# Causal self attention of 256 queries, done by blocks of 128x128

## The chip, the cores and the metric

The kernel runs on all 8 cores of one Trainium2 chip, each core with its own two of the 16 batches; the cores exchange nothing. The metric is the device time of the slowest core in microseconds (us). Engines are named as the profile does: PE (TensorE, its weight loads apart as PEld), DVE (VectorE), ACT (ScalarE), POOL (GpSimd), SP (SyncE, which only issues transfers). PE writes its results to eight banks of 128x512 fp32 (PSUM), from which DVE and ACT read.

## The reference

A batch `x` of 256 rows x 128 passes through four layers that hold five attentions: self, cross, self (causal), cross, cross (with a key mask), then a linear attention. Cross attention reads a context of 1601 rows x 128. All have 16 heads of 8 dimensions:

```
logits = einsum('bhqd,bhkd->bhqk', q, k) / sqrt(8)
logits = where(mask, logits, -1e9)          # third attention: key <= query
w      = softmax(logits, axis=-1)
out    = einsum('bhqk,bhkd->bhqd', w, v)
```

Around them stand the projections, residual additions, layer norms and, after two of the cross attentions, a feed forward block of 512. The change touches the third attention alone: 256 queries against 256 keys, of which query n may see keys 0 to n.

## The kernel before, in words

A job is one attention of one batch, `Job(p, b)`, p = 0 to 4; `p == CAUSAL` (2) is the third. Heads go in pairs (8 pairs, one head in each half `a` of PE's rows) and quads (4 quads of 4 heads). A quad passes through these tasks:

- `mx` (PE, L1150): the scores of one pair with queries down the partitions, to get each query's maximum. In self attention one bank holds 2 x 256 columns: queries 0-127 and 128-255 (index i) against all 256 keys. For the causal job the mask is written first, by a product of an identity with the tile `causal_q` over all 512 columns (L1181), and the scores are added onto it. DVE reduces each bank (L1463) into `neg_max`; in cross attention it goes by chunks of 512 keys into `part_max` (L1460, and L1454 for the last 65 keys), then L1470 joins them.
- `nm` (POOL, L1672): `neg_max` is split into three bf16 parts, by four small instructions.
- `mt` (PE L1195, ACT L1302): the parts are transposed and copied as extra rows into the queries, so that the next scores come out with the maximum subtracted.
- `st` (PE L1086, ACT L1283): the scores again, now with keys down the partitions, two key tiles x two heads in two banks; the causal mask comes first again (L1080, `causal_k`). ACT takes the exponential of 128x1024 at once into `probs`.
- `pv` (PE, L1104): `probs` times the values, accumulated in `out_bank`; `qc` copies the sums out (ACT, L1297).

Before these tasks a job's queries are made: `tT` (transpose, L1223), `qproj`, `qsplit` (DVE, L1474, L1477, L1479) and `qr` (24 products with `pick_q`, L1126). For a cross job the context's keys are projected (`kproj`, L1142), and POOL splits them into three bf16 parts (`ksplit`: L966, L971, L968) and sends them through memory to their place in `kx`. After the attention come `tsu`, `op` and a layer norm: on DVE L1536 to L1554, with two small steps on POOL between. For the linear attention of the last layer POOL makes `phi` from the context (`phik1`, L1712) once it is loaded.

The order of all work is computed when the kernel is built. `make_plan` (L364) runs a small model of the engines: `stages` (L161) gives each task's assumed time on each engine, `urgency` (L283) a rank (lower goes first among tasks ready within 0.32 us), with `U_MX` the rank of `mx`. Its result fixes each engine's order of instructions; on the chip each engine follows its order and waits on semaphores. So a changed number in `stages` or `URGENCY` can move instructions everywhere behind it. The two batches' jobs are woven into each other: while one batch is in its causal job, the other is in a cross job.

## Time and profile before

| | |
|---|---|
| median of 3 runs | 699.74 us (696.85 to 700.59) |
| profiled execution | 694.78 us |
| its span, slowest core (core 6) | 692.8 us |
| the other cores | 682.5 to 689.2 us |
| PE busy | 594.6 us, 86% |
| DVE busy | 532.2 us, 77% |
| ACT busy | 477.5 us, 69% |
| POOL busy | 165.4 us, 24% |

Between the profiled execution and its span lie 2.0 us. PE's busy time counts matmuls that overlap in its pipeline, so a duration in a row is longer than the step from one matmul to the next; steps are read from the start times. A value in square brackets at a row's end is how long the engine was idle before it, and who ended that. Rows of a stretch ("220.00:225.00") give its length, then busy time and count for PE, PEld, DVE, ACT and POOL, then the granted PE clock as a share of full speed (1.00 is 2.4 GHz, 0.50 is 1.2 GHz), the transfer engines' share and GB/s.

### The profile page before, as it was taken

Reading aid. Unit: us, or ns where it says so; the run is one execution under the profiler, and the core shown is the slowest. Engines: PE = TensorE matmul, PEld = TensorE weight load, DVE = VectorE, ACT = ScalarE, POOL = GpSimd, SP = SyncE. Lnnn points to the kernel's source line nnn. Section 1 sums busy time; section 2 is a strip of 40 time slices with the busy share of each in tenths; the row PEclk is TensorE's granted clock in tenths of the full one; section 3 lists DMA queues with packets and bytes.
Section 4 is the critical chain, followed back from the end, with each engine's and each line's share of the span. In section 5 each row is a group of like instructions: output and inputs, shape, how many; then the busy total and the mean of one; then the engine's idle time right before and its main releaser. Section 6 shows DMA issues by size and latency. Waiting matters only on the chain. (4 is left out here: it accounts for less than half of the span.)

```text
span 692.8 us, 16288 instructions; the slowest of 8 cores (682.5 to 692.8 us)
## 1 busy us (share of the span) xinstructions
PE 594.6 (86%) x6305; PEld 278.8 (40%) x6316; DVE 532.2 (77%) x1006; ACT 477.5 (69%) x639; POOL 165.4 (24%) x343
## 2 busy tenths in 40 slices
PE   3978759999895999889999898999999899988971
PEld 2644424333351533434453343543345333433431
DVE  5687386998869567788777969769997799899604
ACT  2669416787784577767766687778878578688780
POOL 4546201063417010101101046255011200311001
PEclk8999866999998899989999999999999999999995
DMA  5245989100458100008300103394039100100000
GB/s 109 79 145 72 147 293 124 22 2 2 145 105 169 40 22 2 1 2 112 80 2 1 49 2 131 116 137 151 2 48 129 26 2 1 50 1 9 2 1 8
DMA packets 12566, 44.04 MB, mean 64 GB/s; under 512 B 1206, under 2 KB 6328, under 8 KB 12362
## 3 DMA queue, kind: packets, MB, share of 16 engines
q0 software_dynamic: 5440, 29.84, 22.7%
q1 hardware_dynamic: 6764, 12.23, 6.5%
q8 instruction: 51, 0.84, 0.5%
q10 hardware_dynamic: 288, 0.95, 0.4%
q14 instruction: 23, 0.19, 0.1%
HBM read 27.67 MB, written 15.04 MB: 62 GB/s over the span
## 5 line engine op out<-in xcount | busy, mean ns | idle before, releaser
L1460 DVE TENSOR_REDUCE part_max<-work 128x1 f32<-128x512 f32 x576 | 358.8, 683 | 53.7 <-PE work L1167 50.2
L1283 ACT ACTIVATE probs<-work 128x1024 f32<-128x1024 f32 (+1 forms) x344 | 338.1, 1026 | 84.8 <-PE work L1086 73.7
L1104 PE MATMUL out_bank<-probs,vx 128*9 128x256 f32 (+1 forms) x2752 | 187.1, 387 | 1.2 <-ACT probs L1283 0.6
L1167 PE MATMUL work<-kx,qx 51*128 51x512 bf16 (+4 forms) x896 | 165.7, 337 | 12.1 <-issue 4.1
L1086 PE MATMUL work<-qx,kx 51*128 51x256 bf16 (+3 forms) x1376 | 131.6, 277 | 26.6 <-ACT probs L1283 12.8
L1086 PEld LDWEIGHTS work<-qx,kx 51*128 51x128 bf16 (+3 forms) x1376 | 55.9, 96 | 96.7 <-issue 32.7
L1167 PEld LDWEIGHTS work<-kx,qx 51*128 51x128 bf16 (+1 forms) x896 | 47.3, 94 | 117.1 <-issue 68.8
L1104 PEld LDWEIGHTS out_bank<-probs,vx 128*9 128x9 f32 (+1 forms) x2752 | 58.5, 91 | 77.1 <-issue 37.5
L1685 POOL CAST max_part<-neg_max 128x8 bf16<-128x8 f32 x40 | 7.9, 197 | 292.2 <-DVE neg_max L1470 226.5
L1302 ACT CAST qx<-work 3x512 bf16<-3x512 f32 x80 | 45.7, 571 | 14.4 <-PE work L1195 13.2
L1463 DVE TENSOR_REDUCE neg_max<-work 128x2 f32<-128x512 f32 x64 | 41.1, 688 | 13.2 <-PE work L1167 7.9
L1126 PE MATMUL work<-q_part,pick_q 128*128 128x256 bf16 x240 | 35.9, 317 | 11.8 <-DVE q_part L1479 10.8
L1338 ACT ACTIVATE qx<-work,ones_q 128x512 bf16<-128x512 f32 x40 | 27.5, 687 | 21.3 <-PE work L1126 18.8
L1699 POOL TENSOR_SCALAR var_eps<-mean_var 128x2 f32<-128x2 f32 x16 | 3.5, 221 | 152.6 <-DVE mean_var L1540 152.6
L1126 PEld LDWEIGHTS work<-q_part,pick_q 128*128 128x128 bf16 x240 | 26.3, 113 | 21.7 <-issue 13.5
L966 POOL TENSOR_TENSOR k_full<-k_full,k_part 128x400 f32<-128x400 f32 (+1 forms) x24 | 22.9, 955 | 22.5 <-ACT k_part L1363 22.2
L1454 DVE TENSOR_REDUCE part_max<-work 128x4 f32<-128x260 f32 x48 | 18.2, 423 | 11.0 <-PE work L1167 11.0
L1488 DVE TENSOR_SCALAR kx<-work,ones_k 128x512 bf16<-128x512 f32 x16 | 12.0, 750 | 12.2 <-PE work L1126 10.2
L968 POOL TENSOR_TENSOR k_part<-k_full,k_part 128x400 bf16<-128x400 f32 (+1 forms) x24 | 21.2, 891 | 0.2
L1511 DVE RECIPROCAL recip<-work 128x16 f32<-128x16 f32 x20 | 5.0, 250 | 20.9 <-PE work L1202 20.7
L1195 PE MATMUL work<-ident_bf,max_part 128*3 128x128 bf16 x320 | 15.6, 218 | 3.6 <-issue 2.4
L1297 ACT COPY quad_out<-out_bank 128x256 f32<-128x256 f32 x28 | 10.5, 375 | 10.1 <-PE out_bank L1104 9.5
(143 smaller groups left out, 535.4 us busy)
## 6 DMA issues: line engine op xcount, KB each, us to landing
kx<-k_parts POOLq DMA_DIRECT2D x12, 1200.8 KB, 19.0
k_parts<-k_part POOLq DMA_DIRECT2D x6, 1200.8 KB, 7.2
k_parts<-k_part POOLq DMA_DIRECT2D x6, 800.5 KB, 4.4
ctx_n<-in_ctxT_dram SPq DMA_DIRECT2D x5, 800.5 KB, 6.7
k_parts<-k_part POOLq DMA_DIRECT2D x6, 400.2 KB, 4.6
w_rest<-in_w_rest_dram SPq DMA_DIRECT2D x2, 930.0 KB, 14.2
phi<-in_mask_dram SPq DMA_DIRECT2D x2, 800.5 KB, 8.0
ctx_n<-in_ctx_dram SPq DMA_DIRECT2D x2, 768.0 KB
```

What stands on the lines that cost most here:

```text
L966: ops.tensor_tensor(f, f, part[:, 0, :], ALU.subtract).then_inc(split.sem, 1)
L968: ops.tensor_tensor(part[:, 2, :], f, part[:, 1, :], ALU.subtract).then_inc(split.sem, 1)
L1086: last = nc.tensor.matmul(score[a][0:m, x, :], kx[k, j.b][half, pr, 128 * tl:128 * tl + m], qx[j.b][half, pr, :], start=j.p != CAUSAL, sto ...
L1104: last = nc.tensor.matmul(out_bank[HEAD_SUMS * h4:HEAD_SUMS * h4 + VW, :], vx[k, j.b][0:m, tl, 4 * quad + h4, :], probs[0:m, slot, a, pair ...
L1126: last = nc.tensor.matmul(banks[0][:, SQ * x:SQ * x + SQ], pick[:, 2 * quad + x, c, :, :], src[:, c, :], start=c == 0, stop=c == 2)
L1167: return nc.tensor.matmul(o_, qx[j.b][half, pair, 128 * i:128 * i + 128], kx[k, j.b][half, pair, at:at + n], start=j.p != CAUSAL, stop=sto ...
L1283: nc.scalar.activation(probs[0:m, n % PROB_SLOTS, :, :, :], score, ACT.Exp).then_inc(probs_ready.sem, 1)
L1302: nc.scalar.copy(qx[j.b][HALF * a:HALF * a + 3, 2 * quad:2 * quad + 2, :], bank[HALF * a:HALF * a + 3, :].rearrange("p (h n) -> p h n", h= ...
L1338: nc.scalar.activation(qx[j.b][:, 2 * quad:2 * quad + 2, :].rearrange("p h n -> p (h n)"), bank[:], ACT.Identity, bias=ones_q[:, 0:1]).the ...
L1454: nc.vector.tensor_reduce(part_max[:, slot - 2, a::2, :, MCHUNKS], s[:, 0:2 * QT * MTAIL].rearrange("q (p i n) -> q p i n", p=2, i=QT), AX ...
L1460: nc.vector.tensor_reduce(part_max[:, slot - 2, h4, i, c:c + 1], s[:], AX_X, ALU.max).then_inc(free, 1)
L1463: nc.vector.tensor_reduce(neg_max[:, slot, :, h4:h4 + 1], s[:].rearrange("q (i n) -> q i n", i=QT), AX_X, ALU.max, negate=True).then_inc(f ...
```

## The change

Only the causal job's arithmetic changes, and two kinds of numbers in the planner. The 256x256 scores are treated as four blocks of 128x128. The block above the diagonal (queries 0-127, keys 128-255) is not computed any more. The block below it is computed without a mask; the mask (now one 128x128 tile, used for both diagonal blocks) is added to the two diagonal blocks by one product of 256 columns. Each bank then holds three blocks instead of four. DVE reduces 3 x 128 columns instead of 2 x 256, into three columns of `neg_max` per head; since queries 128-255 now have two of them, a new DVE instruction per quad joins them (`ALU.min` on the negated maxima), and POOL's `nm` waits for that instead of for the reductions. ACT's exponential covers 768 columns instead of 1024, and in `pv` the second key tile multiplies 128 columns instead of 256. The order of the two halves' products within a task changes as well: both halves' first block, then both masks, then the rest. At the start POOL makes two mask tiles with one instruction each instead of two.

In the planner the causal tasks get shorter assumed times, and `U_MX` goes from 1.5 to 2, for all jobs: `mx` tasks of every self and cross job rank lower against others that are ready. Apart from the mask tiles at the start, the orders of PE, DVE, ACT and POOL are the same up to the first cross job of batch 0 and differ at many places behind it; that of SP is the same throughout.

```diff
     if name == "mx":
-        return [("pe", 0.8 if j.p == CAUSAL else MX_PE), ("dve", 1.3)]
+        return [("pe", 0.55), ("dve", 1.0)] if j.p == CAUSAL else [("pe", MX_PE), ("dve", 1.3)]
...
     if name == "nm":
-        return ([("dve", 0.25)] if cross else []) + [("pool", 1.25)]
+        return ([("dve", 0.25)] if cross else [("dve", 0.15)] if j.p == CAUSAL else []) + [("pool", 1.25)]
...
     if name == "st":
-        return [("pe", 0.7 if j.p == CAUSAL else 0.36), ("act", 0.98)]
+        return [("pe", 0.5), ("act", 0.78)] if j.p == CAUSAL else [("pe", 0.36), ("act", 0.98)]
...
-        return [("pe", 0.6 if t[3] == "tail" else 1.05)]
+        return [("pe", 0.6 if t[3] == "tail" else 0.85 if j.p == CAUSAL else 1.05)]
...
-U_MX = 1.5
+U_MX = 2
...
         part_max = sb("part_max", [128, 2, 4, QT, MCHUNKS + 1])
-        neg_max = sb("neg_max", [128, 4, QT, 4])
+        neg_max = sb("neg_max", [128, 4, QT + 1, 4])
...
                     score = [z.rearrange("p (x n) -> p x n", x=2) for z in banks]
+                    rows = ALL_ROWS if masked(j) else MASK_ROW
...
+                        blocks = [z.rearrange("p (y n) -> p y n", n=128) for z in banks]
+                        def causal_scores(a, y, tl, i, start, stop=True):
+                            half = slice(HALF * a, HALF * a + rows)
+                            return nc.tensor.matmul(blocks[a][:, y, :], kx[k, j.b][half, pair, 128 * tl:128 * tl + 128],
+                                                    qx[j.b][half, pair, 128 * i:128 * i + 128], start=start, stop=stop,
+                                                    tile_position=(HALF * a, 0))
...
-                            nc.tensor.matmul(score[a], ident_bf[:], causal_k[:], start=True, stop=False)
-                    rows = ALL_ROWS if masked(j) else MASK_ROW
-                    for x, (tl, pr) in enumerate([(TAIL, pair), (TAIL, pair + 1)] if s == "tail" else [(tl, pair) for tl in step_tiles(s)]):
+                            causal_scores(a, 1, 0, 1, True)
+                        for a in range(2):
+                            nc.tensor.matmul(blocks[a][:, 0:3:2, :], ident_bf[:], causal_k[:].unsqueeze(1).to_broadcast([128, 2, 128]),
+                                             start=True, stop=False)
+                        for a in range(2):
+                            causal_scores(a, 0, 0, 0, False, False)
+                        for a in range(2):
+                            last = causal_scores(a, 2, 1, 1, False)
+                    tiles = [(TAIL, pair), (TAIL, pair + 1)] if s == "tail" else [(tl, pair) for tl in step_tiles(s)]
+                    for x, (tl, pr) in enumerate(tiles if j.p != CAUSAL else []):
...
                             last = nc.tensor.matmul(score[a][0:m, x, :], kx[k, j.b][half, pr, 128 * tl:128 * tl + m], qx[j.b][half, pr, :],
-                                                    start=j.p != CAUSAL, stop=j.p != CAUSAL or x == 1, tile_position=(HALF * a, 0))
+                                                    start=True, stop=True, tile_position=(HALF * a, 0))
...
                             slot = step_no[made[0 if s == "tail" else pair]] % PROB_SLOTS
-                            last = nc.tensor.matmul(out_bank[HEAD_SUMS * h4:HEAD_SUMS * h4 + VW, :],
+                            seen = slice(0, SQ) if j.p != CAUSAL or x == 0 else slice(SQ // 2, SQ)
+                            last = nc.tensor.matmul(out_bank[HEAD_SUMS * h4:HEAD_SUMS * h4 + VW, seen],
...
-                                                    probs[0:m, slot, a, pair if s == "tail" else x, :],
+                                                    probs[0:m, slot, a, pair if s == "tail" else x, 0:seen.stop - seen.start],
...
                     rows = ALL_ROWS if masked(j) else MASK_ROW
-                    def max_scores(o_, pair, a, i, at, n, stop=True):
+                    def max_scores(o_, pair, a, i, at, n, start=True, stop=True):
...
                         return nc.tensor.matmul(o_, qx[j.b][half, pair, 128 * i:128 * i + 128], kx[k, j.b][half, pair, at:at + n],
-                                                start=j.p != CAUSAL, stop=stop, tile_position=(HALF * a, 0))
-                    for a in range(2):
+                                                start=start, stop=stop, tile_position=(HALF * a, 0))
+                    if j.p == CAUSAL:
+                        blocks = [z.rearrange("p (y n) -> p y n", n=128) for z in banks]
+                        for a in range(2):
+                            ring.wait_free(pe, fills[a])
+                            max_scores(blocks[a][:, 1, :], pair, a, 1, 0, 128)
+                        for a in range(2):
+                            nc.tensor.matmul(blocks[a][:, 0:3:2, :], ident_bf[:], causal_q[:].unsqueeze(1).to_broadcast([128, 2, 128]),
+                                             start=True, stop=False)
+                        for a in range(2):
+                            max_scores(blocks[a][:, 0, :], pair, a, 0, 0, 128, False, False)
+                        for a in range(2):
+                            max_scores(blocks[a][:, 2, :], pair, a, 1, 128, 128, False).then_inc(full[a], 1)
+                    for a in range(2 if j.p != CAUSAL else 0):
...
                         else:
-                            if j.p == CAUSAL:
-                                nc.tensor.matmul(banks[a][:], ident_bf[:], causal_q[:].rearrange("p i n -> p (i n)"), start=True, stop=False)
...
-                                last = max_scores(banks[a][:, i * SQ:(i + 1) * SQ], pair, a, i, 0, SQ, j.p != CAUSAL or i == QT - 1)
+                                last = max_scores(banks[a][:, i * SQ:(i + 1) * SQ], pair, a, i, 0, SQ)
...
                     score = work_banks[0:m, low:high + 1:high - low, :].rearrange("p a (x n) -> p a x n", x=2)
-                    nc.scalar.activation(probs[0:m, n % PROB_SLOTS, :, :, :], score, ACT.Exp).then_inc(probs_ready.sem, 1)
+                    prob = probs[0:m, n % PROB_SLOTS, :, :, :]
+                    if j.p == CAUSAL:
+                        score, prob = (z.rearrange("p a x n -> p a (x n)")[:, :, 0:3 * 128] for z in (score, prob))
+                    nc.scalar.activation(prob, score, ACT.Exp).then_inc(probs_ready.sem, 1)
...
                             nc.vector.tensor_reduce(part_max[:, slot - 2, h4, i, c:c + 1], s[:], AX_X, ALU.max).then_inc(free, 1)
+                        elif j.p == CAUSAL:
+                            h4 = 2 * (task[2] % 2) + a
+                            nc.vector.tensor_reduce(neg_max[:, slot, :, h4:h4 + 1], s[:, 0:3 * 128].rearrange("q (y n) -> q y n", n=128),
+                                                    AX_X, ALU.max, negate=True).then_inc(free, 1)
...
                             h4 = 2 * (task[2] % 2) + a
-                            nc.vector.tensor_reduce(neg_max[:, slot, :, h4:h4 + 1], s[:].rearrange("q (i n) -> q i n", i=QT),
+                            nc.vector.tensor_reduce(neg_max[:, slot, 0:QT, h4:h4 + 1], s[:].rearrange("q (i n) -> q i n", i=QT),
...
                     wait_quad_maxima(dve, j, quad)
-                    nc.vector.tensor_reduce(neg_max[:, slot].rearrange("q i h -> q h i"), part_max[:, slot - 2, :, :, :], AX_X, ALU.max,
+                    nc.vector.tensor_reduce(neg_max[:, slot, 0:QT].rearrange("q i h -> q h i"), part_max[:, slot - 2, :, :, :], AX_X, ALU.max,
...
+                elif name == "nm" and j.p == CAUSAL:
+                    quad = task[2]
+                    slot, old = quad_slot(j, quad)
+                    wait_quad_maxima(dve, j, quad)
+                    nc.vector.tensor_tensor(neg_max[:, slot, 1, :], neg_max[:, slot, 1, :], neg_max[:, slot, 2, :], ALU.min)\
+                        .then_inc(max_ready.sem, 1)
...
                                          pattern=[[-1, 128]], channel_multiplier=1))
-            step(nc.gpsimd.memset(causal_k[:], 0.0))
-            step(nc.gpsimd.memset(causal_q[:], 0.0))
-            for i in range(QT):
-                step(nc.gpsimd.affine_select(out=causal_k[:, i, :], in_=causal_k[:, i, :], compare_op=ALU.is_ge, fill=NEG,
-                                             base=-128 * i, pattern=[[1, SQ]], channel_multiplier=-1))
-                step(nc.gpsimd.affine_select(out=causal_q[:, i, :], in_=causal_q[:, i, :], compare_op=ALU.is_ge, fill=NEG,
-                                             base=128 * i, pattern=[[-1, SQ]], channel_multiplier=1))
+            for causal, mult in ((causal_k, 1), (causal_q, -1)):
+                step(nc.gpsimd.memset(causal[:], 0.0))
+                step(nc.gpsimd.affine_select(out=causal[:], in_=causal[:], compare_op=ALU.is_ge, fill=NEG,
+                                             base=0, pattern=[[mult, 128]], channel_multiplier=-mult))
...
                     slot, old = quad_slot(j, quad)
-                    if k == CROSS:
+                    if k == CROSS or j.p == CAUSAL:
...
                         pool.wait_ge(max_placed.sem, max_placed.at(old + (1,)))
-                    whole, rest = neg_max[:, slot], max_rest[:, slot]
+                    whole, rest = neg_max[:, slot, 0:QT], max_rest[:, slot]
```

The planner's new order shows at three places. First PE in the causal job of batch 0, where its `mx` tasks begin (`kx00`, `qx0` are this job's keys and queries; `kx11`, `qx1` those of the other batch's cross job). Before:

```order
L1181 MATMUL work<-causal_q,ident_bf 128x512
L1167 MATMUL work<-kx00,qx0 128x256 x2
L1181 MATMUL work<-causal_q,ident_bf 128x512
L1167 MATMUL work<-kx00,qx0 128x256 x2
L1086 MATMUL work<-qx1,kx11 128x256 x8
L1181 MATMUL work<-causal_q,ident_bf 128x512
L1167 MATMUL work<-kx00,qx0 128x256 x2
L1181 MATMUL work<-causal_q,ident_bf 128x512
L1167 MATMUL work<-kx00,qx0 128x256 x2
```

and of the change:

```order
L1186 MATMUL work<-kx00,qx0 128x128 x2
L1196 MATMUL work<-causal_q,ident_bf 128x2x128 x2
L1186 MATMUL work<-kx00,qx0 128x128 x4
L1161 MATMUL work<-ctx_n,w_rest 128x400
L1186 MATMUL work<-kx00,qx0 128x128 x2
L1196 MATMUL work<-causal_q,ident_bf 128x2x128 x2
L1186 MATMUL work<-kx00,qx0 128x128 x4
L1104 MATMUL work<-qx1,kx11 128x256 x8
L1186 MATMUL work<-kx00,qx0 128x128 x2
L1196 MATMUL work<-causal_q,ident_bf 128x2x128 x2
```

One `mx` task was four rows (mask and scores, for each half); it is three rows now, with 128, 256 and 2 x 128 columns for each half; a projection of the other batch's cross keys (`ctx_n,w_rest`) stands between the first two tasks.

Second POOL, from the layer norms that end the cross job of batch 0 (`var_eps0`, `rstd0`) on; `k_full1` and `k_part1` are the cross keys of batch 1's next cross job. Before:

```order
L1690 CAST max_part<-max_rest 128x8
L1692 TENSOR_TENSOR max_part<-max_rest,max_part 128x8
L1699 TENSOR_SCALAR var_eps0<-mean_var0 128x2
L1702 TENSOR_TENSOR rstd0<-var_eps0,half_neg 128x2
L966 TENSOR_TENSOR k_full1<-k_full1,k_part1 128x400
L971 CAST k_part1<-k_full1 128x400
L966 TENSOR_TENSOR k_full1<-k_full1,k_part1 128x400
L1699 TENSOR_SCALAR var_eps0<-mean_var0 128x2
L1702 TENSOR_TENSOR rstd0<-var_eps0,half_neg 128x2
L966 TENSOR_TENSOR k_full1<-k_full1,k_part1 128x400
L971 CAST k_part1<-k_full1 128x400
L968 TENSOR_TENSOR k_part1<-k_full1,k_part1 128x400
```

and of the change:

```order
L1740 TENSOR_SCALAR var_eps0<-mean_var0 128x2
L1743 TENSOR_TENSOR rstd0<-var_eps0,half_neg 128x2
L1685 DMA kx10<-k_parts10 48x8x1601 x2
L967 TENSOR_TENSOR k_full1<-k_full1,k_part1 128x400
L972 CAST k_part1<-k_full1 128x400
L969 TENSOR_TENSOR k_part1<-k_full1,k_part1 128x400
L967 TENSOR_TENSOR k_full1<-k_full1,k_part1 128x400
L1726 CAST max_part<-neg_max 128x8
L1728 TENSOR_TENSOR max_rest<-neg_max,max_part 128x8
L1731 CAST max_part<-max_rest 128x8
L1733 TENSOR_TENSOR max_part<-max_rest,max_part 128x8
L972 CAST k_part1<-k_full1 128x400
```

The split of these keys stood among the layer norms of batch 0; now it comes behind the last of them, among the `nm` tasks of the causal job (four rows, from `max_part<-neg_max` on).

Third DVE in the last layer, from the clearing of `ctx_n`, which lets the context's load for `phi` begin, to the split of batch 1's queries (`q_full`, `q_part`). Before:

```order
L1561 MEMSET ctx_n 128x13
L1549 TENSOR_SCALAR ya1<-xa1,mean_var1,rstd1 128x128 x2
L1552 TENSOR_TENSOR ya1<-ya1,rows 128x256
L1554 TENSOR_TENSOR ya1<-ya1,rows 128x256
L1460 TENSOR_REDUCE part_max<-work 128x1 x4
L1454 TENSOR_REDUCE part_max<-work 128x2x2 x2
L1470 TENSOR_REDUCE neg_max<-part_max 128x4x2
L1460 TENSOR_REDUCE part_max<-work 128x1 x4
L1526 TENSOR_TENSOR x_nat1<-work,xa1 128x256
L1530 TENSOR_TENSOR x_nat1<-x_nat1,rows 128x256
L1460 TENSOR_REDUCE part_max<-work 128x1 x6
L1474 TENSOR_TENSOR q_full<-q_full,q_part 128x256
```

and of the change:

```order
L1605 MEMSET ctx_n 128x13
L1493 TENSOR_REDUCE part_max<-work 128x1 x4
L1570 TENSOR_TENSOR x_nat1<-work,xa1 128x256
L1574 TENSOR_TENSOR x_nat1<-x_nat1,rows 128x256
L1493 TENSOR_REDUCE part_max<-work 128x1 x4
L1518 TENSOR_TENSOR q_full<-q_full,q_part 128x256
L1521 CAST q_part<-q_full 128x256
L1523 TENSOR_TENSOR q_part<-q_full,q_part 128x256
```

Between the clearing and the query split stood 14 reductions of 512 columns and a layer norm's last steps; now 8 reductions.

## Rows read from the trace of the kernel before

**Rows 1.** The page: span, and busy time of each engine.
```profile
span 692.8 us, 16288 instructions; the slowest of 8 cores (682.5 to 692.8 us)
PE 594.6 (86%) x6305; PEld 278.8 (40%) x6316; DVE 532.2 (77%) x1006; ACT 477.5 (69%) x639; POOL 165.4 (24%) x343
```

**Rows 2.** Stretches: a causal stage, the last 82 us of cross maxima.
```profile
235.00:256.00 21.00, 19.85 (x216) 8.65 (x217) 14.43 (x23) 14.52 (x18) 3.79 (x17) 1.00 0.05 21
558.00:640.00 82.00, 75.98 (x910) 31.25 (x906) 76.78 (x148) 64.05 (x76) 10.53 (x25) 1.00 0.05 13
```

**Rows 3.** Timeline, PE: one causal mx task (start us, us, what).
```profile
246.43 0.39 PE L1181 MATMUL work<-causal_q,ident_bf 128*128 128x512 bf16 x1
...
247.40 0.39 PE L1167 MATMUL work<-kx,qx 51*128 51x256 bf16 x2 [0.26 <-issue]
247.71 0.62 PE L1104 MATMUL out_bank<-probs,vx 128*9 128x256 f32 x8
```

**Rows 4.** Timeline, PE: one causal st task and what follows.
```profile
369.37 0.60 PE L1080 MATMUL work<-causal_k,ident_bf 128*128 128x512 bf16 x2
369.90 0.39 PE L1086 MATMUL work<-qx,kx 51*128 51x256 bf16 x4
370.23 0.39 PE L1181 MATMUL work<-causal_q,ident_bf 128*128 128x512 bf16 x1
```

**Rows 5.** Chain that ended last: time, share in us, engine and line.
```profile
593.69 0.24 PE work L1167 x7
...
621.76 0.98 PE out_bank L1104 x16
...
628.49 0.55 PE out_bank L1104 x8
```

**Rows 6.** Groups by line and shape, DVE: busy us, mean ns.
```profile
L1460 DVE TENSOR_REDUCE part_max<-work 128x1 f32<-128x512 f32 x576 | 358.8, 683 | 53.7 <-PE work L1167 50.2 <-POOL max_part L1685 0.4
...
L1454 DVE TENSOR_REDUCE part_max<-work 128x4 f32<-128x260 f32 x48 | 18.2, 423 | 11.0 <-PE work L1167 11.0
...
L1470 DVE TENSOR_REDUCE neg_max<-part_max 128x8 f32<-128x32 f32 x24 | 4.5, 189 | 4.6 <-DVE part_max L1454 2.7 <-issue 0.7
```

**Rows 7.** Groups by line and shape, ACT.
```profile
L1283 ACT ACTIVATE probs<-work 128x1024 f32<-128x1024 f32 x320 | 315.6, 1027 | 80.7 <-PE work L1086 71.3 <-ACT k_part L1363 1.4 <-ACT hid L1386 1.4
```

**Rows 8.** Timeline, layer norm of batch 0 ahead of the causal job.
```profile
218.47 5.18 DVE L1554 TENSOR_TENSOR ya<-ya,rows 128x256 f32<-128x256 f32 x1
218.97 0.95 POOL L966 TENSOR_TENSOR k_full<-k_full,k_part 128x401 f32<-128x401 f32 x1
...
221.64 1.73 POOL L968 TENSOR_TENSOR k_part<-k_full,k_part 128x400 bf16<-128x400 f32 x2
...
223.80 0.66 PE L1223 MATMUL work<-ident,ya 128*128 128x128 f32 x2 [6.40 <-DVE ya L1554]
```

**Rows 9.** One line: count, duration ns least/median/most, first and last start.
```profile
L1554 DVE TENSOR_TENSOR ya<-ya,rows x12: 424/424/5185, 198.9 to 690.2; 128x256 f32<-128x256 f32 x12
```

**Rows 10.** The 5 us behind that stall.
```profile
225.00:230.00 5.00, 4.99 (x17) 3.28 (x18) 2.70 (x7) 3.63 (x7) 0.00 (x0) 0.50 0.35 133
```

**Rows 11.** Timeline: 24 pick products elsewhere, then around the last query split.
```profile
287.06 2.79 PE L1126 MATMUL work<-q_part,pick_q 128*128 128x256 bf16 x24
...
525.27 0.17 DVE L1559 MEMSET ctx_n<- 128x129 f32 x1
...
540.61 4.42 POOL L1712 TENSOR_SCALAR phi<-ctx_n 128x1664 f32<-128x1664 f32 x1 [6.29 <-DMA ctx_n<-in_ctx_dram]
...
541.60 2.64 DVE L1474 TENSOR_TENSOR q_full<-q_full,q_part 128x256 f32<-128x256 f32 x1
...
545.79 4.29 PE L1126 MATMUL work<-q_part,pick_q 128*128 128x256 bf16 x24 [2.49 <-DVE q_part L1479]
```

**Rows 12.** Timeline, the start: POOL's last setup, ACT's first projection.
```profile
6.31 2.72 POOL L1623 MEMSET vx<- 128x32 f32 x4
...
11.88 0.47 ACT L1327 ACTIVATE q_full<-work,w_first 128x256 f32<-128x256 f32 x1 [5.09 <-issue]
```

6 lines of the change are left out of this document (3 added, 3 removed).

## The prediction

> **What bounds the kernel now.** The page comes first: PE is busy 86% of the span, DVE 77%, ACT 69% [rows 1]. No engine is alone at its limit, so the stretches decide. In the first causal stage (235 to 256 us) PE is busy 19.85 of 21 us at full clock, DVE 14.43 and ACT 14.52 [rows 2]: there PE sets the pace, and a matmul less is time less. From 558 to 640 us PE (75.98 of 82 us) and DVE (76.78) are both close to full [rows 2]; the causal jobs are over by then, so this stretch only starts earlier when they get shorter.
>
> Next come the holes in PE's timeline. Two of those behind the start and ahead of the end matter. At 218.47 us a DVE addition of the layer norm took 5.18 us, where 424 ns is its usual time [rows 8, 9], while POOL ran one key split after another, from the one that starts at 218.97 to the pair that ends at 223.37; PE waited 6.40 us for it [rows 8]. In the 5 us from 225 on PE was busy but at a granted clock of 0.50 [rows 10]. The same happens at 541.60, where the first step of a query split took 2.64 us beside a POOL instruction of 4.42 us; PE was idle 2.49 us, and its 24 pick products then took 4.29 us, against 2.79 us elsewhere [rows 11].
>
> **PE's work that goes.** I read steps from start to start. A causal `mx` task begins at 246.43 and what follows it at 247.71: 1.28 us, 0.32 for each of mask, scores, mask, scores [rows 3]. 512 columns at 2.4 GHz are 0.213 us, so each change between mask (all rows) and scores (row halves) costs 0.107. The two masks of an `st` task agree: 0.53 us from 369.37 to 369.90 is 2 x 0.213 + 0.107 [rows 4]; and eight narrow products in two halves (65 columns, 7 of them recorded) take 0.24 [rows 5], which also shows that weight loads don't hold such small ones up much.
>
> - `mx` after: the unmasked blocks of both halves side by side, 128 columns, 0.053 + 0.107 = 0.16; both masks, 2 x 256 columns, 0.213 + 0.107 = 0.32; two blocks for each half, 256 columns, 0.21. Sum 0.69; 16 tasks (8 pairs, 2 batches) save 16 x 0.59 = 9.4 us.
> - `st`: 370.23 - 369.37 = 0.86 before [rows 4], 0.69 after; 16 x 0.17 = 2.7 us.
> - `pv`: 16 records take 0.98 us and 8 take 0.55 [rows 5], so the second key tile is 0.43; half its columns are 0.2 less; 8 tasks, 1.6 us, taken as 1.4 since the loads stay.
>
> That is 13.5 us of PE. The bounds are 0 (another engine steps in) and 13.5. I take 11: PE is 94% busy there, and ACT, with eight exponentials close together in the new order of the first stage, has hardly less to do than PE.
>
> **DVE and ACT in these tasks.** A reduction costs 683 ns for 512 columns and 423 for 260 [rows 6], so 1.03 ns a column: 384 columns cost 551 ns, and 32 of them save 4.2 us. Eight new joins cost some 0.2 us each by the nearest row (189 ns) [rows 6], and as much again for waiting on DVE's own last reduction. DVE's sum is about zero; it lies beside PE's work. An exponential of 768 columns costs between 770 ns (in proportion) and 1027 [rows 7]; 16 of them save 0 to 4 us, off the path. Less mask setup on POOL brings nothing: POOL's setup ends at 6.31 + 2.72 = 9.03 us, and the first projection is not read by ACT before 11.88 [rows 12].
>
> **The stall at 218 us.** In the new order the split of batch 1's keys stands behind the last layer norm of batch 0. It can't run beside it, since the key projections that feed it now come behind that norm's transpose on PE. So the 5.18 us become 0.42: 4.8 us of PE's 6.40 idle go, and about 1.6 stay. The slow clock lasted from the end of the hole to about 230 us, some 6 us, of which half, 3, was lost; I take 2 back, as a hole of 1.6 us may lower it again. Together 7; the bounds are 0 (another norm or split meets POOL) and 9.5.
>
> **The stall at 541 us.** POOL's `phi` step waits for its transfer, 540.61 - 525.27 = 15.3 us behind the clearing [rows 11]. After, only eight reductions (5.5 us) and two additions (some 0.9 us) stand between the clearing and the query split, so the split is done before `phi` starts. PE's 2.49 us and the 1.5 us of slow pick products go: 4; bounds 0 and 4.
>
> **What is added.** The key split of batch 1 now runs on POOL beside the first causal stage. The new join reads two SBUF tiles, as the stalled addition did; behind it on DVE wait the next pairs' reductions, and behind those the banks that PE's next `mx` needs, so a blocked join stops PE. POOL's own `nm` steps stand behind splits in its queue as well. The bounds are 0 and 5.18 us for each of the four quads of that stage [rows 8], 20.7 in all. Nearest is one POOL instruction of 0.95 us [rows 8] a quad, as PE feeds the splits a chunk at a time: I take 4 us. The reductions themselves are no worry: 576 of them average 683 ns through all of POOL's bursts [rows 6].
>
> The Trainium skill, "SBUF — State Buffer", section "Who interferes with whom", says that a DVE instruction with two SBUF inputs contends with a GpSimd instruction that reads SBUF, that the later one is blocked until the other is done, and that `tensor_reduce` never contends; this speaks against the join. By its lock of one instruction the join waits at most one split step, 3.8 us over four quads; by the row of 5.18 us, longer than any one split step beside it, it is up to 20.7. The trace agrees on who blocks whom and not on how long.
>
> At the end, 14 exponentials instead of 13 follow the last copy of maxima on ACT, at 1.03 us each [rows 7]: 1 us. The rest of the reordering (`U_MX`) I cost at 0: from the last job's `tsu` on, DVE has 54 reductions of 512 columns instead of 52, and one `phi` step less, so the end is alike. Its bounds are -7 and +7, the size of the one stall that the order of before happened to make.
>
> **Sum**, against the profiled execution (694.78 us, of which the span is 692.8): -11 - 7 - 4 + 4 + 1 = -17, so 677.8. The median shown, 699.74, is 5 above that execution; the same -17 gives 683.
>
> **Rivals.**
>
> 1. *The stalls move instead of going.* Other layer norms or query splits meet POOL's splits, and joins are blocked. For it: the planner's numbers hold nothing of this blocking, and the order of the last two thirds is new. Against: the two largest lose their partner in the order. Then -11 + 1 and half the joins' upper bound, +10, is 0; with part of the stalls gone, -6: 694 to 700.
> 2. *PE's saving is not passed on.* ACT and the chain from `mx` over the join, POOL and `mt` to `st` set the causal stages. For it: the join lengthens that chain by some 0.4 us a quad. Against: PE at 94%. Then only the stalls count: -7 - 4 + 4 + 1 = -6: 694.
> 3. *Slower: the joins starve.* In the first causal stage DVE waits out POOL's bursts at all four quads, 20.7 us, and PE, idle in between, runs its 20 us of work there in part at the clock of 0.50, another 10. It decides from about three full bursts on. Then -11 - 4 + 20.7 + 10 - 7 + 1 = +10: 710. Against: the split comes in four chunks, each behind its own projection on PE, not in one burst.
> 4. *The order alone* (`U_MX`): mx tasks ranked later leave DVE with work for the end, 1.4 us for each pair of reductions pushed behind the last free place. For it: DVE is nearly full from 558 on. Against: the counts above. It would take the sum to -10: 690.
>
> By the rule of the skill named above, the joins cost 3.8 us and the forecast stands as it is.
>
> **Chances.** Forecast 0.60 (its own range 675 to 690), rival 1 0.14, rival 2 0.10, rival 4 0.10, rival 3 0.06. A measurement of this kernel can tell about 0.5% (3.5 us) from no change. Faster by more: the forecast, rivals 2 and 4, and half of rival 1, 0.86 in round numbers. Within 0.5%: rest of rival 1, 0.08. Slower: 0.06. The range that should hold 8 in 10 goes from 669 (all of PE's 13.5 us, 13.5 of the two stalls, no new one, and half of the reordering's -7: -31) to 696 (rivals 2 and 4 within, most of rival 1 without).
>
> **What would show it.** Right: a causal `mx` from start to start near 0.7 us and `st` near 0.7; the reductions of 384 columns near 550 ns; no DVE addition over 1 us ahead of the causal job of batch 0, and PE's hole there under 2 us; the pick products of the last split near 2.8 us. Wrong: a join of several us, or PE holes in the first causal stage; a `phi` step beside a query split; PE under 85% in the causal stages with ACT or POOL as releaser; more than a hole or two of PE over 2 us at places that had none.

## The result, and the profile after

The changed kernel takes 687.35 us (median of 4 runs, 685.66 to 691.96), 0.9875 of the kernel before (95% interval 0.9832 to 0.9919): 8.7 us faster, between 5.7 and 11.7. The ratio is that of the fast runs, and not of the two medians of this measurement (698.30 us before, in 4 runs), which lie 11 us apart. The forecast was 17 us faster, 683 us. The time lies in the range, but the sum was twice too large, and three of its terms were not merely of another size.

The page after, with the lines that answer [rows 1, 6] (the execution shown took 691.96 us):

```profile
span 689.9 us, 16431 instructions; the slowest of 8 cores (671.7 to 689.9 us)
...
PE 586.5 (85%) x6380; PEld 277.7 (40%) x6380; DVE 525.2 (76%) x1014; ACT 472.9 (69%) x639; POOL 162.4 (24%) x341
...
q8 instruction: 52, 0.85, 0.6%
...
L1496 DVE TENSOR_REDUCE neg_max<-work 128x3 f32<-128x384 f32 x32 | 16.5, 554 | 8.6 <-PE work L1186 7.5
```

By the two pages PE is busy 8 us less than before, and its idle time has grown by 5. The page before lacks 11 of 6316 matmuls (x6305 against x6316 weight loads in [rows 1]), which it counts as idle; by the medians of the eight cores the busy time falls by 8.4 us and the idle time grows by 3.8. So work went, and holes came. The new tasks do what they were meant to do. The timeline of PE (start us, us, what) shows a causal `mx` from 237.81 to 238.42, 0.61 us, and three `st` tasks one after another from 250.11 to 251.92, 0.60 us each:

```profile
237.81 0.23 PE L1186 MATMUL work<-kx,qx 51*128 51x128 bf16 x2
237.98 0.39 PE L1196 MATMUL work<-causal_q,ident_bf 128*128 128x256 bf16 x2
238.30 0.28 PE L1186 MATMUL work<-kx,qx 51*128 51x128 bf16 x4
238.42 0.38 PE L1104 MATMUL work<-qx,kx 51*128 51x256 bf16 x4
...
250.11 0.23 PE L1086 MATMUL work<-qx,kx 51*128 51x128 bf16 x2
...
251.92 0.38 PE L1186 MATMUL work<-kx,qx 51*128 51x512 bf16 x2
```

The group of the narrower exponentials on ACT (busy us, mean ns):

```profile
L1316 ACT ACTIVATE probs<-work 128x768 f32<-128x768 f32 x16 | 12.4, 810 | 4.9 <-PE work L1086 4.4 <-ACT qx L1335 0.3
```

And the line of the joins (count, ns least/median/most, first and last start):

```profile
L1514 DVE TENSOR_TENSOR neg_max<-neg_max x8: 161/162/166, 232.5 to 360.6; 128x4 f32<-128x4 f32 x8
```

The reductions take 554 ns (551 were forecast), and no join is held up: 162 ns each. POOL's key splits do run in the first causal stage, but the joins hardly meet them: of the 64 joins of the eight cores only 3 began while a POOL instruction ran, each within its last 0.1 us. So the runs don't show whether a join can be held.

Where the time went is best read from four stretches. The mark is the start of a set of 24 pick products (`qr` of a job), of which each core has ten; each number is the median over the eight cores of one profiled execution. A goes from the fourth set (near 100 us) to the fifth (before 223, after 214), B from there to the ninth (both causal stages lie in it), C to the tenth (the last query split stands at its end), D to the end of the span. In the last column is the ratio to the kernel before, with its 95% interval. The experiments stand here with the two kernels, since all are read from it:

| kernel | A | B | C | D | ratio |
|---|---|---|---|---|---|
| before | 123.4 | 231.4 | 84.7 | 147.1 | 1 |
| changed | 114.2 | 222.7 | 93.5 | 149.2 | 0.9875 (0.9832 to 0.9919) |
| e1 arithmetic, old order | 123.1 | 224.6 | 85.0 | 145.5 | 0.9871 (0.9838 to 0.9904) |
| e2 order alone | 114.2 | 231.4 | 89.4 | 149.0 | 0.9923 (0.9892 to 0.9954) |
| e3 phi behind split | 114.2 | 221.9 | 90.7 | 147.3 | 0.979 (0.9763 to 0.9817) |
| e4 code shift | 117.7 | 221.9 | 88.2 | 148.4 | 0.9994 (0.9968 to 1.002) |
| e5 old order, two waits | 121.1 | 225.4 | 83.2 | 145.5 | 0.9824 (0.9795 to 0.9854) |
| e6 phi in five | 114.1 | 221.7 | 90.8 | 147.9 | 0.9819 (0.9783 to 0.9855) |
| e7 split behind norm | 121.7 | 232.6 | 84.7 | 147.7 | 0.9952 (0.9926 to 0.9977) |
| e8 rank back | 125.2 | 220.4 | 87.1 | 151.4 | 0.9938 (0.9914 to 0.9962) |
| e9 load behind code | 114.2 | 225.7 | 86.8 | 152.1 | 0.9872 (0.9842 to 0.9902) |
| e10 both | 114.3 | 225.2 | 86.9 | 150.9 | 0.9881 (0.9845 to 0.9917) |
| e11 phi in two | 114.3 | 222.3 | 91.3 | 148.0 | 0.9832 (0.9798 to 0.9866) |
| e12 split behind keys | 118.1 | 224.8 | 83.2 | 145.9 | 0.9764 (0.9729 to 0.9799) |

Against the kernel before, the changed one is 9.2 us ahead in A and 8.7 in B, and gives back 8.8 in C and 2.1 in D; that leaves 7.0. A holds the stall at 218 us, which has gone as forecast: the addition ahead of the transpose takes 0.42 us, where [rows 8] had 5.18, and the two sets of pick products follow at full clock, 2.78 us each. Behind them stands a new hole of PE, in the middle of an `mx`, for which the trace names no engine ("issue"). Timeline of core 4:

```profile
213.73 0.42 DVE L1598 TENSOR_TENSOR ya<-ya,rows 128x256 f32<-128x256 f32 x1
...
214.99 0.44 PE L1253 MATMUL work<-ident,ya 128*128 128x128 f32 x2
...
220.38 2.78 PE L1145 MATMUL work<-q_part,pick_q 128*128 128x256 bf16 x24
...
223.13 2.78 PE L1145 MATMUL work<-k_part,pick_k 128*128 128x256 bf16 x24
...
229.49 0.23 PE L1186 MATMUL work<-kx,qx 51*128 51x128 bf16 x1 [2.88 <-issue]
```

And the stall at 541 us, which was to go, has grown. The clearing is at 522.70, the split begins at 535.28, POOL's `phi` step at 535.43; the cast between the two subtractions lasts 4.27 us beside it, PE waits 4.19, and its pick products then take 5.17 us (2.49 and 4.29 before, [rows 11]). All eight cores show it, with 2.95 to 4.19 us of PE's idle time against 1.3 to 3.6. Timeline of core 4:

```profile
522.70 0.17 DVE L1603 MEMSET ctx_n<- 128x129 f32 x1 [0.37 <-ACT vx L1348]
...
535.28 0.41 DVE L1518 TENSOR_TENSOR q_full<-q_full,q_part 128x256 f32<-128x256 f32 x1
...
535.43 4.53 POOL L1753 TENSOR_SCALAR phi<-ctx_n 128x1664 f32<-128x1664 f32 x1 [15.86 <-DMA ctx_n<-in_ctx_dram]
...
535.84 4.27 DVE L1521 CAST q_part<-q_full 128x256 bf16<-128x256 f32 x1
...
540.15 0.42 DVE L1523 TENSOR_TENSOR q_part<-q_full,q_part 128x256 bf16<-128x256 f32 x1
...
540.72 5.17 PE L1145 MATMUL work<-q_part,pick_q 128*128 128x256 bf16 x24 [4.19 <-DVE q_part L1523]
```

### The profile page after: what moved, and what is told of

The parts are those of the page before. It is cut to its first block and busy times, and to the rows that moved or that the text cites. A ratio compares the mean times of both kernels' runs of the same rounds, so it can differ in the third digit from the quotient of the medians.

```text
span 689.9 us, 16431 instructions; the slowest of 8 cores (671.7 to 689.9 us)
## 1 busy us (share of the span) xinstructions
PE 586.5 (85%) x6380; PEld 277.7 (40%) x6380; DVE 525.2 (76%) x1014; ACT 472.9 (69%) x639; POOL 162.4 (24%) x341
## 5 line engine op out<-in xcount | busy, mean ns | idle before, releaser
L1316 ACT ACTIVATE probs<-work 128x1024 f32<-128x1024 f32 (+2 forms) x344 | 333.3, 1015 | 80.5 <-PE work L1104 67.1
L1123 PE MATMUL out_bank<-probs,vx 128*9 128x256 f32 (+2 forms) x2752 | 188.7, 389 | 3.6 <-issue 2.2
L1186 PE MATMUL work<-kx,qx 51*128 51x512 bf16 (+5 forms) x928 | 163.4, 330 | 16.2 <-issue 6.3
L1104 PE MATMUL work<-qx,kx 51*128 51x256 bf16 (+3 forms) x1312 | 121.1, 277 | 25.8 <-ACT probs L1316 14.2
L1186 PEld LDWEIGHTS work<-kx,qx 51*128 51x128 bf16 (+1 forms) x928 | 47.8, 94 | 123.1 <-issue 73.9
L1104 PEld LDWEIGHTS work<-qx,kx 51*128 51x128 bf16 (+3 forms) x1312 | 52.8, 96 | 88.1 <-ACT probs L1316 36.5
L1145 PE MATMUL work<-q_part,pick_q 128*128 128x256 bf16 x240 | 34.6, 311 | 12.3 <-DVE q_part L1523 11.3
L1496 DVE TENSOR_REDUCE neg_max<-work 128x3 f32<-128x384 f32 x32 | 16.5, 554 | 8.6 <-PE work L1186 7.5
L1500 DVE TENSOR_REDUCE neg_max<-work 128x2 f32<-128x512 f32 x32 | 20.2, 685 | 3.1 <-PE work L1186 1.2
L1330 ACT COPY quad_out<-out_bank 128x256 f32<-128x256 f32 x28 | 10.5, 374 | 15.3 <-PE out_bank L1123 14.8
## 6 DMA issues: line engine op xcount, KB each, us to landing
kx<-k_parts POOLq DMA_DIRECT2D x12, 1200.8 KB, 17.6
```

What stands on the lines that cost most here:

```text
L1104: last = nc.tensor.matmul(score[a][0:m, x, :], kx[k, j.b][half, pr, 128 * tl:128 * tl + m], qx[j.b][half, pr, :], start=True, stop=True, t ...
L1123: last = nc.tensor.matmul(out_bank[HEAD_SUMS * h4:HEAD_SUMS * h4 + VW, seen], vx[k, j.b][0:m, tl, 4 * quad + h4, :], probs[0:m, slot, a, p ...
L1145: last = nc.tensor.matmul(banks[0][:, SQ * x:SQ * x + SQ], pick[:, 2 * quad + x, c, :, :], src[:, c, :], start=c == 0, stop=c == 2)
L1186: return nc.tensor.matmul(o_, qx[j.b][half, pair, 128 * i:128 * i + 128], kx[k, j.b][half, pair, at:at + n], start=start, stop=stop, tile_ ...
L1316: nc.scalar.activation(prob, score, ACT.Exp).then_inc(probs_ready.sem, 1)
L1500: nc.vector.tensor_reduce(neg_max[:, slot, 0:QT, h4:h4 + 1], s[:].rearrange("q (i n) -> q i n", i=QT), AX_X, ALU.max, negate=True).then_in ...
```

## The experiments: the change in its parts

**e1: the arithmetic in the old order.** The planner gets its old numbers, and the joins are put into DVE's order behind the reductions that they join:

```diff
-U_MX = 2
+U_MX = 1.5          # and the old stages of mx, nm, st and pv
 PLAN, ORDER, BANK_OF = make_plan()
+for _nm in [t for t in PLAN if t[0] == "nm" and t[1].p == CAUSAL]:
+    ORDER["dve"].insert(max(i for i, t in enumerate(ORDER["dve"]) if t[0] == "mx" and ...) + 1, _nm)
```

> The new block arithmetic (narrow causal score blocks, reductions of 384 columns, joins, narrower causal sums) in exactly the order of the kernel before: the old planner numbers and U_MX = 1.5, with the eight joins put right behind the reductions that they join. Theory A, the saved PE work reaches the end: in the changed kernel a causal mx runs 0.61 us from start to start against 1.28, an st 0.60 against 0.86, a pv about 0.2 less, so 16 x 0.67 + 16 x 0.26 + 8 x 0.2 = 16 us of PE go; some of it waits on ACT, so 11 to 16 us faster than before, while the stalls near 218 and 541 us stay as they were. Theory B, the saving is not passed on (ACT and the chain over the joins set the causal stages): within 4 us of the kernel before.

Measured: 0.9871, that is 9.0 us faster (6.7 to 11.3), in B 6.8 and in D 1.6. It is below theory A's 11 to 16, which the interval just reaches, and outside theory B's 4. The reason is seen in the first causal stage, from one set of pick products to the next, here on core 5 (columns: length, busy time of PE, PEld, DVE, ACT and POOL, granted clock, DMA share, GB/s). The kernel before:

```profile
220.66:278.70 58.04, 55.54 (x575) 24.38 (x573) 42.59 (x79) 42.02 (x56) 5.54 (x23) 0.98 0.02 9
```

The same stage of e1:

```profile
219.68:274.32 54.64, 49.90 (x607) 23.98 (x606) 40.80 (x83) 40.32 (x56) 5.53 (x23) 0.98 0.03 9
```

PE's busy time falls by 5.6 us, the stretch by 3.4, so PE's idle time in it grows from 2.5 us to 4.7. In the whole of B PE's busy time falls by 11.2 us (216.0 to 204.8, medians; for the kernel before without cores 0 and 6, whose profiles lack the 11 matmuls) and B by 6.8. So the 11 us that the prediction took did go from PE, and about three fifths of them are passed on.

That PE lost 11 us and not 13.5 (the prediction's upper bound) or 16 (the expectation) is in part because the durations from start to start had been read where a task ran alone. Where narrow score products of the next task follow, they begin while the last pair of the `mx` still runs, as here on PE of core 0 in the kernel before:

```profile
240.77 0.39 PE L1181 MATMUL work<-causal_q,ident_bf 128*128 128x512 bf16 x1
...
241.74 0.28 PE L1167 MATMUL work<-kx,qx 51*128 51x256 bf16 x1
241.74 0.28 PE L1086 MATMUL work<-qx,kx 51*128 51x256 bf16 x1
...
241.86 0.72 PE L1086 MATMUL work<-qx,kx 51*128 51x256 bf16 x7
```

The other task's eight products were partly paid for within the 1.28 us. What is not passed on goes into short holes that the old stage did not have, like this one on PE of core 0 in e1, for an exponential of the other batch:

```profile
242.58 0.40 PE L1106 MATMUL work<-qx,kx 51*128 51x256 bf16 x4 [0.52 <-ACT probs L1318]
```

The 1.6 us of D go with the stall at 541 us, which was to stay as it was and became small by itself: PE waits at most 0.91 us there (1.33 to 3.60 before), and the pick products take 2.78 us on seven cores (median before 4.10).

**e2: the order alone.** The new numbers in the kernel before, without the joins:

```diff
-        return [("pe", 0.8 if j.p == CAUSAL else MX_PE), ("dve", 1.3)]
+        return [("pe", 0.55), ("dve", 1.0)] if j.p == CAUSAL else [("pe", MX_PE), ("dve", 1.3)]
 ...                 # nm, st and pv likewise
-U_MX = 1.5
+U_MX = 2
+ORDER["dve"] = [t for t in ORDER["dve"] if t[0] != "nm" or t[1].p != CAUSAL]
```

> The arithmetic of the kernel before in exactly the order of the changed kernel (new planner numbers, U_MX = 2, no joins). If the order gives what the prediction said (the stall near 218 us gone, 7 us, the one near 541 us gone, 4 us), it is 11 us faster than before. By the trace of the changed kernel the stall near 541 us is larger instead (PE idle 2.9 to 4.2 us on all eight cores against 1.3 to 3.6), the last stretch is 2 us longer, and PE stops of 1.5 to 2.9 us came up near 229, 324 and 457 us: then it is within 4 us of the kernel before, on either side. If the prediction's rival of an order that costs (mx ranked later) holds, it is over 4 us slower.

Measured: 0.9923, 5.4 us faster (3.2 to 7.6), a little more than the second theory allowed and half of the first. The table has it in two pieces: A is 9.2 shorter, C 4.7 and D 1.9 longer. e1 and e2 together make 14.4; the whole change makes 8.7. The two are not independent, and the section on PE's code shows one thing that they share.

**e8: the rank back.** Of the planner's edits, only `U_MX` is undone:

```diff
-U_MX = 2
+U_MX = 1.5
```

> The changed kernel with the rank of the mx tasks back at U_MX = 1.5 (the new planner costs stay), so that the order is made anew by the costs alone. Theory A, the rank is what costs the 5 to 7 us that the new order loses behind 390 us: 4 to 7 us faster than the changed kernel. Theory B, the losses are meetings of POOL with DVE and of code packets with key loads, which any new order deals out afresh: the time lies anywhere within 6 us of the changed kernel, and its trace has such meetings at other places, among them again a layer norm or query split beside a POOL burst.

Measured: 0.9938, so 4.4 us slower than the changed kernel, not faster: theory A is wrong. The trace bears out theory B. The norm of batch 0 meets the key split again, on seven of eight cores with 6.4 us of PE's idle time; core 0's timeline has the rows of [rows 8] once more:

```profile
217.75 5.20 DVE L1598 TENSOR_TENSOR ya<-ya,rows 128x256 f32<-128x256 f32 x1
...
223.09 0.66 PE L1253 MATMUL work<-ident,ya 128*128 128x128 f32 x2 [6.42 <-DVE ya L1598]
```

So the 9 us of A hang on `U_MX` = 2, and the planner gains them without knowing it: none of its numbers speaks of the meeting.

## The experiments: the last query split

**e3: phi behind the split.** One wait on POOL ahead of the first `phi` step; no instruction is moved:

```diff
                     if b == 0:
+                        pool.wait_ge(q_split.sem, q_split.at((Job(j.p, B - 1), "part2")))
                         pool.wait_ge(k_split[CROSS].sem, ...)
```

> The changed kernel, in which POOL's first phi step also waits until the last query split is done on DVE; no instruction is moved. If the split is held up by the phi step beside it: the split's cast, 4.27 us before, takes about 0.3 and its subtractions 0.42; PE's hole ahead of the pick products falls from 4.19 to about 1.0 us, the pick products run at full clock (2.8 us instead of 5.2), and the kernel is 4 to 6 us faster than the changed one. If PE waits there for something else (the projection, ACT), the hole stays and the time is the same within 1.5 us.

Measured: 0.979, some 6 us faster than the changed kernel, as expected. On core 0 the split takes its 1.3 us, PE waits 0.21, the products take 2.78, and `phi` starts 0.2 us behind the split's end (timeline):

```profile
528.46 0.41 DVE L1518 TENSOR_TENSOR q_full<-q_full,q_part 128x256 f32<-128x256 f32 x1
...
529.92 2.78 PE L1145 MATMUL work<-q_part,pick_q 128*128 128x256 bf16 x24 [0.21 <-DVE q_part L1523]
...
529.96 4.42 POOL L1753 TENSOR_SCALAR phi<-ctx_n 128x1664 f32<-128x1664 f32 x1 [17.20 <-DVE q_part L1523]
```

PE's wait is 0.21 on all eight cores. The table gives 2.8 of the gain to C and 1.9 to D, which begins with those products. In the old order the same wait is worth less: C falls by 1.8 from e1 to e5, D not at all. So the change did not take 4 us from this stall, it added about 3. That compares with e1, where the stall is small already; against the kernel before the rows give some 2.5: the medians of the eight cores go from 1.83 to 3.26 for PE's wait and from 4.10 to 5.22 for the products.

**e6 and e11: phi in five pieces, and in two.** How long is DVE held? The step of 1664 columns is cut into instructions that follow one another on POOL:

```diff
+                    if b == 0:
+                        for at in (0, 3, 6, 9):         # e11: one of 7 tiles, then the rest
+                            nc.gpsimd.tensor_scalar(phi[:, at:at + 3], ctx_n[:, at:at + 3, 0:D], 0.0, None, ALU.min)
+                    rest = slice(12 if b == 0 else 0, 13)
-                    nc.gpsimd.tensor_scalar(phi[:], ctx_n[:, :, 0:D], ...)
+                    nc.gpsimd.tensor_scalar(phi[:, rest], ctx_n[:, rest, 0:D], ...)
```

> The changed kernel with POOL's first phi step cut into five instructions (four of 384 columns, one of 128) that follow one another without a wait; nothing else differs. If DVE is held up by one POOL instruction and gets its turn between two: no step of the last query split takes over 1.5 us, PE's hole ahead of the pick products falls below 2 us from 2.9 to 4.2, and the kernel is 1 to 4 us faster than the changed one. If POOL instructions that follow back to back leave DVE no turn, as the addition of 5.18 us beside six of them suggests: one step of the split still takes 2.5 to 4.3 us and the time is that of the changed kernel within 1.5 us.

> The changed kernel with POOL's first phi step in two instructions, of 896 and 768 columns. In five pieces no step of the split beside it took over 0.6 us, where one instruction of 1664 columns had held it for 2.7 to 4.3. If DVE is held for the length of one POOL instruction, a step of the split takes 1 to 2.4 us here and the time lies halfway between the changed kernel and the one with five pieces; if it is held only by the one long instruction, the steps take under 0.8 us and the time is that with five pieces, 4 us faster than the changed kernel.

Measured: 0.9819 and 0.9832, about 4 and 3 us faster than the changed kernel (the intervals of all three overlap, so the steps' durations say more than the times). The timeline of core 0 of e6:

```profile
525.76 4.58 POOL L1755 TENSOR_SCALAR phi<-ctx_n 128x384 f32<-128x384 f32 x4 [16.03 <-DMA ctx_n<-in_ctx_dram]
...
526.00 0.42 DVE L1521 CAST q_part<-q_full 128x256 bf16<-128x256 f32 x1
...
526.45 0.43 DVE L1523 TENSOR_TENSOR q_part<-q_full,q_part 128x256 bf16<-128x256 f32 x1
```

Core 6 of e11, which shows the longest step of all its cores:

```profile
526.33 2.46 POOL L1754 TENSOR_SCALAR phi<-ctx_n 128x896 f32<-128x896 f32 x1 [15.67 <-DMA ctx_n<-in_ctx_dram]
...
526.37 1.17 DVE L1518 TENSOR_TENSOR q_full<-q_full,q_part 128x256 f32<-128x256 f32 x1
...
527.68 0.29 DVE L1521 CAST q_part<-q_full 128x256 bf16<-128x256 f32 x1
```

In e6 DVE's steps pass, in 0.29 to 0.61 us, beside pieces of 1.2 us; in e11 they take 0.29 to 1.17 us beside one of 2.46. Only the single instruction of 4.4 us held them for most of its length, and by a pattern that all sixteen cores of the kernel before and the changed one show: a subtraction that began beside it ended 0.80 us ahead of its end, and the cast 0.15 us behind its end, whenever they had begun. So how early in the `phi` step the split comes decides how long PE waits. That POOL instructions in a row leave DVE no turn is refuted by e6. That DVE is held for the length of one instruction fits the long one to within 0.8 us, and not the pieces: on core 0 of e11 a subtraction took its usual 0.42 us inside a piece of 2.60. The Trainium skill, "SBUF — State Buffer", section "Who interferes with whom", has an exclusive lock by which the later instruction waits until the other is done. For the long instruction the trace nearly agrees, for the pieces it does not; the measurement decides, and what sets the length of the hold stays open.

## The experiments: the norm and the key split

**e7: the split behind the norm.** In the kernel before, POOL's third step of the key split waits for the last layer norm of batch 0:

```diff
                 if name == "ksplit" and k == CROSS:
+                    if task[1:] == (Job(3, 1), "rest", 2):
+                        V(pool, Job(1, 0), "lnC.b")
                     split_keys(pool, nc.gpsimd, j, *task[2:])
```

> The kernel before, unchanged but for one wait on POOL: the key split of batch 1 begins its third step only when the last layer norm of batch 0 is done on DVE. It measures the stall near 218 us by itself. By the prediction's step it is worth 7 us (4.8 of PE's hole and 2 of the slow clock behind it), by the stretch from 100 to 225 us of the changed kernel 9 us: 7 to 9 us faster than the kernel before, the addition back at 0.42 us and PE's hole near 1.6. If the hole is hidden behind something else that is late anyway, it is under 3 us.

Measured: 0.9952, 3.4 us faster (1.6 to 5.2); half of what was expected, and in A only 1.7. The norm is free, 0.42 us, but what is late next is the query split behind it: its three steps take 2.19, 1.23 and 1.05 us beside the same POOL instructions, where they need 0.42, 0.29 and 0.43, and PE waits 4.30 us one task further on, on all eight cores. Timeline of core 0:

```profile
213.14 0.42 DVE L1554 TENSOR_TENSOR ya<-ya,rows 128x256 f32<-128x256 f32 x1
...
215.85 0.84 POOL L937 DMA_DIRECT2D k_parts<-k_part  x1
...
216.30 2.19 DVE L1474 TENSOR_TENSOR q_full<-q_full,q_part 128x256 f32<-128x256 f32 x1 [1.54 <-ACT q_part L1328]
...
216.71 0.96 POOL L966 TENSOR_TENSOR k_full<-k_full,k_part 128x401 f32<-128x401 f32 x1
...
221.10 3.14 PE L1126 MATMUL work<-q_part,pick_q 128*128 128x256 bf16 x14 [4.30 <-DVE q_part L1479]
```

**e5: the arithmetic, the old order and both waits** (e1 with the waits of e3 and e7).

> The new arithmetic in the order of the kernel before (as in the run of the arithmetic alone), with two waits added on POOL: its key split of batch 1 begins its third step only when the last layer norm of batch 0 is done on DVE, and the first phi step waits for the last query split. If the gains add up: 9 us of the arithmetic (measured), 9 us of the stretch from about 100 to 225 us (123 us in the old order, 114 in the new one) and 2 to 3 us of the query split, so 19 to 21 us faster than the kernel before. If the waits only move the stalls (a key split that is 3 us late delays the keys of batch 1, another norm meets it), 9 to 12 us faster, as the arithmetic alone.

Measured: 0.9824, 12.3 us faster, just above the second expectation and far from the first. Against e1 the table has it 2.0 ahead in A and 1.8 in C (the `phi` step), and 0.8 behind in B; the rest of A's 9 is missing for e7's reason.

**e12: the split behind the keys too.** In e5, POOL now waits until the queries and keys of batch 0's causal job are split:

```diff
-                        V(pool, Job(1, 0), "lnC.b")
+                        made = (Job(2, 0), "part2", len(KCHUNK[SELF]) - 1)
+                        pool.wait_ge(k_split[SELF].sem, k_split[SELF].at(made))
```

> The new arithmetic in the order of the kernel before with two waits on POOL, as in the run that had them already, but the key split of batch 1 now begins its third step only when the queries and keys of batch 0's causal job have been split on DVE as well, not only when the layer norm is done. If the meeting of that key split with DVE is what costs the stretch from 100 to 225 us its 9 us: the query split takes 1.3 us instead of 4.5, PE's hole of 4.3 us ahead of the pick products falls to about 1, the products run at full clock, and the kernel is 4 to 6 us faster than with the wait for the norm alone (0.975 of the kernel before). If the key split, 3 to 4 us later, now holds up something else, it stays within 2 us of that run (0.982).

Measured: 0.9764 (679.54 us), 4 us faster than e5 and 16 faster than the kernel before; with e3 the best of all. The timeline of core 0:

```profile
219.79 0.43 DVE L1520 TENSOR_TENSOR q_full<-q_full,q_part 128x256 f32<-128x256 f32 x1 [1.54 <-ACT q_part L1363]
...
220.69 0.43 DVE L1525 TENSOR_TENSOR q_part<-q_full,q_part 128x256 bf16<-128x256 f32 x1
...
221.27 2.78 PE L1147 MATMUL work<-q_part,pick_q 128*128 128x256 bf16 x24 [0.97 <-DVE q_part L1525]
```

The hole is 0.97, the clock full, on all eight cores. The meeting of POOL's key split with DVE is a chain of three: the norm, the query split and the split of batch 0's own keys. Out of its way, A falls to 118.1 us in the old order, from 123.1 in e1: 5.0 of the 8.9 us by which the new order (114.2) is ahead. For these five the cause is shown, and the new order is not needed for them. The other 3.9 us of A were not traced.

## The experiments: PE's code

Behind 120 us the changed kernel has PE holes with "issue" as releaser, inside a task, where no semaphore stands: at 221 and 229 us (2 cores), 312 to 325 us (7 cores) and 446 to 457 us (6 cores), 1.5 to 2.9 us. The profile of the kernel before has no such hole over 1.3 us on any core. The third one of the changed kernel on core 4, between the sixth and seventh of eight products, when the load of keys that POOL issued at 437.03 was still running (timeline):

```profile
437.03 1.30 POOL L1685 DMA_DIRECT2D kx<-k_parts  x2 [4.40 <-DMA k_parts<-k_part]
...
454.46 0.61 PE L1123 MATMUL out_bank<-probs,vx 65*9 65x256 f32 x6
...
457.28 1.01 PE L1123 MATMUL out_bank<-probs,vx 65*9 65x256 f32 x2 [2.21 <-issue]
```

The stretch behind it, columns as above:

```profile
457.00:464.00 7.00, 6.72 (x44) 1.89 (x47) 2.95 (x6) 2.83 (x4) 1.50 (x2) 0.52 0.15 25
```

The granted clock is 0.52 for these 7 us, so the stop costs 2.2 us and as much again and more. In e3, where the last split is out of the way, the six cores with this stop need 90.5 to 93.8 us for C, the two without it 86.6 and 88.1.

Where do they stand in PE's program? Counted in the built program, with two instructions for each pass of a product (weights, product) and one for each semaphore instruction, it has 13,375 instructions (the trace, counted in this way, 13,373); the three stops are ahead of number 3772, 5821 and 8635, which leave 188, 189 and 187 when divided by 256. The page shows 52 packets of instructions, 0.85 MB; 13,375 / 256 is 52.2, so a packet is a block of 256 instructions. Such a packet is on the wire as soon as PE passes a boundary in quiet stretches (428.04, packet at 428.99, on core 4); but behind the boundary at 440.61, shortly after the key load had begun, the packet came at 453.83, and PE stood still at the next boundary. The Trainium skill, "Runtime: NRT & Kernel Launch", section "Instruction fetch mechanics", says that code comes in blocks of 16 KiB, 256 instructions, fetched while the block before runs, and that this is mostly hidden. The trace agrees on the size; what it adds is that a load of keys uncovers it: from 442 to 452 us the transfer engines' share is 1.03 to 1.04, against 0.49 from 425 to 437.

**e4: PE's code shifted by half a block.**

```diff
         def _(pe):
+            for _ in range(128):
+                pe.sem_inc(code_shift, 1)
```

> The changed kernel with 128 instructions that do nothing (increments of a semaphore nobody reads) at the very start of PE's program, while PE waits for its first transfer. Counted through PE's program, the stops near 229, 324 and 457 us all lie at the same place modulo 256 instructions, the size of one packet of PE's instruction queue (16 KB), and the packet ahead of each came 11 to 13 us later than in quiet stretches, during a load of keys. If PE waits there for its code: the three stops are gone from these matmuls; any that remain lie 128 instructions earlier in the program, and the kernel is 2 to 8 us faster than the changed one (a stop is 2 to 3 us and a stretch at the low clock behind it). If it is a wait on another engine, the stops stay at the same matmuls and the time is the same within 1.5 us.

Measured: 0.9994, no gain. The cause is plain: the 128 increments take longer than PE's first wait. Its first product starts at 20.52 us on core 0 (6.82 in the changed kernel), and the first pick products at 24.1 us on every core instead of 12.0 (median). From there to the end the run takes 661.7 us, the changed kernel 668.8, so 7 us were won and 12 paid. On the question itself it is clear: the three stops are gone from their matmuls, and the new ones (core 0: 135.77 us; others near 243 and 334) stand at numbers 1723, 4027 and 6075, each of which leaves 187. A hole at the start of a task, by contrast, kept its product (core 4: 82.07 us in the changed kernel, 90.19 here). The first of the new stops on PE of core 0:

```profile
135.77 1.03 PE L1126 MATMUL out_bank<-probs,vx 128*9 128x256 f32 x3 [1.87 <-issue]
```

**e9 and e10: the key loads behind the boundary**, without and with e3's wait:

```diff
                 elif name == "kspread" and k == CROSS:
+                    after_code = {Job(3, 0): 84, Job(3, 1): 131, Job(4, 0): 200, Job(4, 1): 243}.get(j)
+                    if after_code is not None:
+                        pool.wait_ge(scores_ready.sem, after_code)
```

> The changed kernel in which POOL issues each of the last four loads of keys only after PE has passed its next boundary of 256 instructions, told by the first score step behind it; PE's own program is not touched, so the boundaries stay at the same matmuls. In the changed kernel a load was issued 0.7, 6.0 and 2.4 us ahead of such a boundary, the code packet asked for there came 11 to 13 us later, and PE stopped at the boundary after that. If PE waits there for its code, the request is now in the queue ahead of the load: the stops near 229, 324 and 457 us go or fall under 1 us, and the kernel is 3 to 7 us faster than the changed one. If the stops have another cause, they stay, and the time is the same within 1.5 us or worse by the later keys.

> The same, and the wait that keeps the first phi step behind the last query split (6 us faster than the changed kernel by itself). If both losses are separate: 9 to 13 us faster than the changed kernel, about 675 us. If they share their cause or the one hides the other: as the better of the two alone, about 681 us.

Measured: 0.9872 and 0.9881; neither is faster than the changed kernel, and e10 is 6 us slower than e3 alone. The stops at 229 and 457 us are gone (one of a block later is left on one core of e9), but the one near 324 has moved on by one block, to number 6075, on all eight cores of e9; and the later loads cost elsewhere: on core 0 POOL's maxima come 1.33 us late, and ACT's copy of the sums 2.79 us. PE and POOL of core 0 in e9:

```profile
325.16 0.68 PE L1123 MATMUL out_bank<-probs,vx 128*9 128x256 f32 x8 [3.03 <-issue]
...
508.01 0.39 PE L1225 MATMUL work<-ident_bf,max_part 128*3 128x128 bf16 x8 [1.33 <-issue]
...
526.84 2.78 PE L1145 MATMUL work<-q_part,pick_q 128*128 128x256 bf16 x24 [0.21 <-DVE q_part L1523]
...
531.76 4.42 POOL L1756 TENSOR_SCALAR phi<-ctx_n 128x1664 f32<-128x1664 f32 x1 [22.73 <-DMA ctx_n<-in_ctx_dram]
...
538.11 1.90 PE L1123 MATMUL out_bank<-probs,vx 128*9 128x256 f32 x16 [2.79 <-ACT quad_out L1330]
```

C is 6.7 us shorter than in the changed kernel, B 3.0 and D 2.9 longer. But e9 moved more than the code: with the key load later, the context for `phi` lands later too, and `phi` starts 17 to 20 us behind the clearing on all eight cores (12 to 13 in the changed kernel), when the last query split is done and PE's wait there is 0.21 us without e3's wait. So e10's wait has nothing left to do, and the two losses were not separate in these runs. Against e3, where the split is as free, e9 has C 3.9 shorter, about what the stop cost there, B 3.8 and D 4.8 longer.

So that PE waits for its code at these places is shown by the places and by the shift, and the time of C fits it; how to be rid of it is not shown. All holes of 1.3 us or more inside a task that were counted, in e1, e2, e4 and e9 too, leave 187 to 189. e1 and e2 have the stop near 460 to 469 us on two cores each, the changed kernel on six: this is part of why the two gains don't add up.

## Why the prediction was right or wrong

- **PE's work that goes, -11:** the work was sized rightly, its passing on was not. PE's busy time in B falls by 11.2 us in e1, but B by 6.8 (by 8.7 in the new order, the changed kernel against e2). The step that failed is "a matmul less is time less": with PE 94% busy, 4.4 of the 11.2 us came back as short holes, half of them or more with "issue" as releaser (1.6 to 3.6 us in B on core 2), the rest behind DVE and ACT. The new tasks were foreseen at 0.69 and take 0.61 and 0.60.
- **DVE and ACT in these tasks:** 554 ns against 551, 810 within 770 to 1027, the joins 0.16 each. Right.
- **The stall at 218 us, -7:** it went, with 9.2 in A, of which e12 shows 5 to be the meeting with the key split; the rest was not traced. The step reckoned with one partner, the norm. e7 shows that the query split stood next in line; it is free in the new order because that order moves the key split behind it as well, which the step did not say. That much was luck.
- **The stall at 541 us, -4:** wrong in sign, about +3 (+2.5 by the rows). The step that failed is "so the split is done before `phi` starts". It added up DVE's busy time between the clearing and the split, 6.4 us, and took that for the time until the split. In the trace it is 12.6 us (522.70 to 535.28), as DVE waits for PE and ACT in between, and `phi` starts 12.7 us behind the clearing, not 15.3. The two arrive together.
- **What is added, +4:** nothing. 8 joins of 0.16 us, none held up. The step that failed is that joins and key splits meet: 3 of 64 did, for less than 0.1 us. That a join would be held if they met is neither shown nor refuted.
- **The end, +1:** nothing to be seen; with the `phi` step out of the way D is 147.3 against 147.1.
- **The rest of the reordering, 0 (bounds -7 and +7):** some +8, just outside its bounds. C has 8.8 more. About 1 of them is the longer wait at 541 us (the slow products behind it lie in D), and 3 to 4 are the code stop near 450 us: in e3 the median of the six cores with it is 91 us, the two without it need 86.6 and 88.1. Some 4 stay open: the old order with the split as free (e5) needs 83.2 for C. They need not all be waits, for PE is busy 80.3 us on the core with 86.6, and 78.0 in e5, at full clock in both, as the new order puts other tasks into this stretch.

Rival 1, that stalls move instead of going, came true in part: the forecast took the two that it knew for the only ones. Two of the prediction's signs of being wrong came up, the `phi` step beside a query split and PE holes over 2 us at places that had none. Rival 2 is true for two fifths of PE's saving, and falls as a whole with e1; rival 3 falls with the joins; rival 4 with e2, for the order by itself brings 5.4 us, and with e8, where the rank taken back costs 4.4.

By terms: -9 (A), -9 (B), +3 (the last query split), +4 (code), +4 (open) is -7, as the four stretches have it; the time measured over all runs fell by 8.7 (5.7 to 11.7). Against the forecast's terms the split was off by +7, the rest of the reordering by +8 and PE's work by +2, the joins by -4, the stall at 218 us by -2 and the end by -1. That the time lies in the range at all owes something to this cancelling.

## What to carry to other kernels

When an order changes, a meeting of two engines is not gone because its old partner was moved: list what now stands beside each long POOL instruction, one task further on as well, and take elapsed time, with the waits in it, for the question of what comes first. Work saved on the busiest engine is not yet time saved: here its busy time fell by 11.2 us and the stretch by 6.8, so ask which waits will come to light. What an order gains by luck can often be had by a wait that says what was meant: two of them in the old order (e12) beat the new order by 8 us, and the new order with one (e3) comes within 2 us of that.

## What the runs showed of the hardware

- PE can stop for its own code: 1.3 to 3.2 us, at places that lie a multiple of 256 instructions apart in the program, to within two. In the stop shown the block was asked for early in a load of keys (17.6 us to land, median) and came 13 us later. More instructions ahead (e4) move the places. A low granted clock follows (0.52 for 7 us).
- DVE beside POOL: one `tensor_scalar` of 1664 columns (4.4 us) holds a DVE cast for up to 4.27 us and a subtraction up to 3.28 in the changed kernel, until 0.15 us behind its end and 0.80 ahead of it; DVE's reductions beside it go on at 0.68 us each (e1). The same work in pieces of 384 columns holds the steps little (0.29 to 0.61 us), in pieces of 896 up to 1.17. A DVE instruction that had begun 0.41 us ahead of POOL's was held as well (2.19 us, e7); there, and at the 5.18 us of [rows 8], POOL was issuing a transfer when it began. What decides how long a step is held was not settled.
- An instruction that only increments a semaphore costs PE about 0.15 us: 128 of them, and the first product at 20.52 us.
